# DLRM tower on one core: the last gathered group of the second tile in two parts, a hot product ahead of a wait, and the output products of three tiles at the end

## What was changed

Three things are changed. Of tile 1's last group, the last two fields get a semaphore of their own; VectorE turns the first four fields when they have landed and the last two when those have, and ScalarE copies each part when it is turned. The third hot product stands ahead of the wait for the last turned weights on TensorE's queue. At the end, the output products of tiles 4 to 6 are moved from ahead of the last tile's second dense layer to behind it, after those of tiles 0 to 3.

```diff
--- before.py
+++ after.py
@@ -22,6 +22,8 @@
 MB = MS + BS
 GROUPS = (range(0, M0), range(M0, B0), range(B0, B0 + BH), range(B0 + BH, FIELDS))
 LATE = range(1, len(GROUPS))
+
+LAST1 = FIELDS - 2
 
 HOT = range(0, M0)
 
@@ -328,6 +330,7 @@
         ids_loaded = [sem(f"ids_loaded{t}") for t in range(2)]
         gathered = [[sem(f"gathered{t}_{n}") for n in range(len(GROUPS))] for t in range(2)]
         late_gathered = [[sem(f"late_gathered{t}_{n}") for n in range(len(GROUPS))] for t in range(2)]
+        last_gathered, r_feats_made = sem("last_gathered"), sem("r_feats_made")
         gather_started = sem("gather_started")
         ident_zeroed, ident_made = sem("ident_zeroed"), sem("ident_made")
         s1_steps = sem("s1_steps")
@@ -522,6 +525,8 @@
                 for n, fields in enumerate((first, *GROUPS[1:])):
                     done = (late_gathered if late else gathered)[t % 2][n]
                     for f in late_fields(t, n) if late else fields:
+                        if t == 1 and f >= LAST1:
+                            done = last_gathered
                         pool.indirect_dma_start(
                             rows[t % 2][:, f * K:(f + 1) * K], None, tables[f],
                             bass.IndirectOffsetOnAxis(ap=idx[t % 2][:, f:f + 1], axis=0),
@@ -610,6 +615,12 @@
                                              warm_row_sb[0:size, c:c + 1], None, ALU.is_equal)
                 last.then_inc(warm_ready, 1)
 
+            def turn(t, fs):
+                fk = slice(fs.start * K, fs.stop * K)
+                dve.transpose(feats[:, :, fs].rearrange("p r f -> p f r"),
+                              rows[t % 2][:, fk].rearrange("p (f k) -> p f k", k=K))
+                return dve.transpose(feats_ps[:, fs, :].rearrange("p f r -> p (f r)"), rows[t % 2][:, fk])
+
             def transpose(g, t, n, late=False, first=0):
 
                 fs = slice(max(GROUPS[n].start, first), GROUPS[n].stop)
@@ -620,10 +631,7 @@
                     dve.wait_ge(gathered[t % 2][n], 16 * (fs.stop - fs.start))
                 else:
                     dve.wait_ge(gathered[t % 2][n], (g + (t // 2 + 1)) * (16 * len(GROUPS[n])))
-                fk = slice(fs.start * K, fs.stop * K)
-                dve.transpose(feats[:, :, fs].rearrange("p r f -> p f r"),
-                              rows[t % 2][:, fk].rearrange("p (f k) -> p f k", k=K))
-                dve.transpose(feats_ps[:, fs, :].rearrange("p f r -> p (f r)"), rows[t % 2][:, fk]).then_inc(feats_made[n], 1)
+                turn(t, fs).then_inc(feats_made[n], 1)
 
             def ones_by(to, row, f0, n):
                 return dve.tensor_copy(to[:, :, row:row + n], feats_ps[:, f0:f0 + n, :].rearrange("p f r -> p r f"))
@@ -708,7 +716,14 @@
                 first_rows_of_b()
 
             def early_r(t):
-                transpose(0, t, 3)
+                if t:
+
+                    for fs, there in ((slice(GROUPS[3].start, LAST1), gathered[t][3]),
+                                      (slice(LAST1, FIELDS), last_gathered)):
+                        dve.wait_ge(there, 16 * (fs.stop - fs.start))
+                        turn(t, fs).then_inc(feats_made[3] if fs.stop == FIELDS else r_feats_made, 1)
+                else:
+                    transpose(0, t, 3)
                 feats_there(0, t, 3)
                 last_rows_of_b()
 
@@ -1068,8 +1083,8 @@
                     last = pe.transpose(banks[0:n, TURN_BANKS[k % 3], i * H:(i + 1) * H], weights, ident[:, :])
                 last.then_inc(turn_made, 1)
 
+            hot(2)
             pe.wait_ge(turn_kept, TURNS)
-            hot(2)
 
             pe.wait_ge(hot_kept, 2)
             z2_first(0, 0, start=True)
@@ -1097,8 +1112,6 @@
                 pe.matmul(banks[:, bank, 0:P], wt1_z[:, 1, m * P:(m + 1) * P], z_sb[:, 1, :],
                           start=False, stop=True).then_inc(last_h1_made, 1)
             pe.wait_ge(h2_kept, TILES - 1)
-            for c in range(TOP2 // P):
-                outputs(c, range(Q, TILES - 1))
             for c in range(TOP1 // P):
                 pe.wait_ge(last_h1_kept[c], 1)
                 for m, bank in enumerate(H2_BANKS):
@@ -1107,8 +1120,9 @@
                     if c == TOP1 // P - 1:
                         last.then_inc(last_h2_made, 1)
 
-            for c in range(TOP2 // P):
-                outputs(c, range(Q))
+            for tiles in (range(Q), range(Q, TILES - 1)):
+                for c in range(TOP2 // P):
+                    outputs(c, tiles)
             for c in range(TOP2 // P):
                 pe.wait_ge(last_h2_kept[c], 1)
                 last = outputs(c, (TILES - 1,))
@@ -1132,6 +1146,9 @@
             def columns(g, t, n, lo, hi):
 
                 act.wait_ge(feats_made[n], g * 2 + (t + 1))
+                return copy_columns(lo, hi)
+
+            def copy_columns(lo, hi):
                 for q in range(Q):
                     part = slice(q * K, (q + 1) * K)
                     last = act.activation(blocks[part, :, q, 1 + lo:1 + hi], feats[part, :, lo:hi], ACT.Copy)
@@ -1232,7 +1249,9 @@
             keep_hot(1)
             keep_hot(2)
             first_columns(0, 1)
-            last_columns(0, 1)
+            act.wait_ge(r_feats_made, 1)
+            copy_columns(B0 + BH, LAST1)
+            columns(0, 1, 3, LAST1, FIELDS).then_inc(blocks_made, 1)
             keep_z(0, 0)
             tile(0, 1, first=True)
             for t in range(HOT0, TILES - 1):
```

## The program it belongs to

```python
e = jnp.stack([tbl_0[ids[:, 0]], ..., tbl_25[ids[:, 25]]], axis=1)   # 1024 x 26 x 32
x1 = einsum('bik,bjk,hij->bhk', e, e, W1) + b1                       # 128 x 26 x 26 weights
x2 = einsum('bik,bjk,hij->bhk', x1, e, W2) + b2                      # 128 x 128 x 26 weights
z = jnp.sum(jnp.concatenate([x1, x2], axis=1), axis=-1)              # 1024 x 256
h = jnp.concatenate([z, dense_ctx], axis=1)                          # + 16
h = jnp.maximum(h @ W_top1 + b_top1, 0.0)                            # 512
h = jnp.maximum(h @ W_top2 + b_top2, 0.0)                            # 256
y = h @ W_top3                                                       # 1024 x 1
```

## Baseline

| what | value |
|---|---|
| time, median of 3 runs | 242.6 us (241.69 to 242.78) |
| time of the profiled execution | 243.41 us |
| its span | 241.6 us |
| TensorE busy (PE) | 223.0 us, 92% of the span |
| VectorE (DVE) busy | 158.3 us, 66% |
| GpSimd (POOL) busy | 154.1 us, 64% |
| ScalarE (ACT) busy | 126.1 us, 52% |
| chain that ended last | PE 63%, POOL 21%, issue 7%, DMA 5%, ACT 2% |

### Profiler output for the unedited kernel

The page is one execution under the profiler, slowest core; times in us unless marked ns, Lnnn a source line. Parts: engine busy times, 40 slices in busy tenths (PEclk is TensorE's granted clock), DMA queues, the critical chain, the costliest instruction groups (busy, mean ns, idle before and its releaser), DMA issues.

```text
span 241.6 us, 9269 instructions
## 1 busy us (share of the span) xinstructions
PE 223.0 (92%) x4107; PEld 199.5 (83%) x4107; DVE 158.3 (66%) x438; ACT 126.1 (52%) x236; POOL 154.1 (64%) x162
## 2 busy tenths in 40 slices
PE   0699989877897999999999999999999999999995
PEld 0266548777697788999999999999999999999994
DVE  6979699999938999993792099059319707911001
ACT  0277765458655503662674376258439626735221
POOL 5777777787777777777777777777777774000000
PEclk9999999999999999999999999999999999999999
DMA  6960463223460341312130213213122221210200
GB/s 129 341 211 15 107 201 90 70 53 61 96 174 16 69 115 25 74 20 58 21 81 14 64 26 69 54 24 78 32 47 46 46 61 18 62 38 15 61 4 1
DMA packets 15043, 16.80 MB, mean 70 GB/s; under 512 B 4977, under 2 KB 12866, under 8 KB 15003
## 3 DMA queue, kind: packets, MB, share of 16 engines
q1 hardware_dynamic: 10043, 13.66, 20.8%
q0 software_dynamic: 4960, 2.55, 7.2%
HBM read 10.51 MB, written 0.00 MB: 44 GB/s over the span
## 4 chain that ended last, share of the span: by engine, by line
PE 63%; POOL 21%; issue 7%; DMA 5%; ACT 2%; DVE 0%; SPq 0%; POOLq 0%
POOL rows L525 21%; PE banks L927 19%; PE banks L918 13%; PE banks L910 12%; PE banks L966 4%; PE banks L992 4%; PE banks L958 3%; PE banks L959 3%; DMA sums<-sums 2%; DMA rows<-in_tbl,idx 2%; PE banks L948 1%; ACT sums L1165 1%; PE banks L1105 1%; PE banks L1003 1%; DMA idx<-in_ids 1%
## 5 line engine op out<-in xcount | busy, mean ns | idle before, releaser
L525 POOL DMA_INDIRECT rows<-in_tbl,idx x155 | 152.5, 984 | 48.0 <-issue 46.3
L1165 ACT ACTIVATE sums<-banks 75x504 f32<-75x504 f32 (+2 forms) x72 | 49.8, 702 | 39.5 <-PE banks L918 24.8
L927 PE MATMUL banks<-sums,wr_mem 115*128 115x128 f32 (+3 forms) x496 | 60.4, 278 | 0.2
L927 PEld LDWEIGHTS banks<-sums,wr_mem 115*128 115x128 f32 (+3 forms) x496 | 57.2, 192 | 1.3 <-issue 0.3
L1137 ACT ACTIVATE blocks<-feats 32x640 f32<-32x640 f32 (+1 forms) x64 | 36.3, 568 | 12.8 <-DVE banks L626 12.0
L743 DVE TENSOR_TENSOR h_sb<-banks,h_dense 128x512 f32<-128x512 f32 x7 | 4.8, 689 | 52.8 <-PE banks L959 52.8
L910 PE MATMUL banks<-blocks,pairs 128*75 128x72 f32 x512 | 36.1, 230 | 2.5 <-ACT blocks L1137 2.5
L918 PE MATMUL banks<-blocks,pairs 64*59 64x54 f32 (+1 forms) x2048 | 36.8, 219 | 1.7 <-issue 1.2
L910 PEld LDWEIGHTS banks<-blocks,pairs 128*75 128x75 f32 x512 | 35.4, 148 | 3.5 <-issue 2.0
L918 PEld LDWEIGHTS banks<-blocks,pairs 64*59 64x59 f32 (+1 forms) x2048 | 33.6, 132 | 5.0 <-issue 2.5
L643 DVE TENSOR_TENSOR pairs<-banks,feats 128x512 f32<-128x512 f32 (+3 forms) x32 | 33.8, 1056 | 0.0
(11 more groups left out here) (81 smaller groups left out, 219.5 us busy)
## 6 DMA issues: line engine op xcount, KB each, us to landing
rows<-in_tbl,idx POOLq DMA_INDIRECT x155, 4.1
sums<-sums SPq DMA_DIRECT2D x8, 216.0 KB
hot_tables<-in_tbl SPq DMA_DIRECT2D x8, 125.0 KB
sums<-sums SPq DMA_DIRECT2D x8, 120.0 KB
wr_mem<-in_w_t SPq DMA_DIRECT2D x1, 896.0 KB, 8.3
wr_mem<-in_w_t SPq DMA_DIRECT2D x1, 768.0 KB, 6.2
hot_idx<-in_hot_ids SPq DMA_DIRECT2D x2, 384.0 KB, 5.6
sums<-sums SPq DMA_DIRECT2D x8, 90.0 KB
```

The lines of the kernel that those rows point to most:

```text
L525: pool.indirect_dma_start(rows[t % 2][:, f * K:(f + 1) * K], None, tables[f], bass.IndirectOffsetOnAxis(ap=idx[t % 2][:, f:f + 1], axis=0) ...
L927: last = pe.matmul(z_ps[:, 1, :], wr[0:n, unit, :], sums[0:n, unit, :], start=(start and unit == units[0]), stop=(unit == Z2_LAST[-1]))
L1165: act.activation(sums[0:ROWS[c], UNIT0[c]:UNIT0[c] + COLS[c], :].rearrange("w c (h n) -> w h c n", h=HALVES)[:, :, :, r0 * QH:(r0 + n) * Q ...
```

## Forecast, written ahead of the run

The prediction took TensorE as nearly always busy from tile 1 on, with tile 1's start bound by its last gather. It summed 0.83 - 0.1 + 0.3 to about 1.0 us less: 241.6 us, range 240.9 to 242.4.

## Timing with the edit

Run time stayed within half a per cent, down by 0.39%.

| kernel | median | runs |
|---|---|---|
| before | 242.57 us (241.08 to 243.27) | 20 |
| after | 241.28 us (240.68 to 245.03) | 20 |

The ratio of after to before is 0.9961, with a 95% interval of 0.9945 to 0.9978: about 0.95 us faster (0.53 to 1.33). The profiled execution of after took 242.51 us with a span of 240.7 us, against 241.6 us for the span of before. Busy times hardly moved: TensorE 222.5 us, VectorE 158.8, ScalarE 127.1, GpSimd 153.5.

What follows compares the result with a forecast made beforehand.

Steps and rivals of the forecast that it cites:

- 0.83 us from the split of tile 1's last group: At tile 1's start: after the last landing, the transpose pair takes 0.40 us less and the four copies 0.43 less.
- 0.1 us given back: At tile 1's start: VectorE, which makes one-hot factors next, gets only 0.40 us earlier, so 0.1 us was allowed as lost.
- 0.3 us from the moved outputs: At the end: second dense layer starts about 0.5 us earlier; twelve products fall behind it, so 0.3 us is counted.
- The split's step: Before tile 1: first four fields are handled while VectorE (4.71 us) and ScalarE (3.70 us) idle, leaving 64 columns after the last landing.
- Its sizes: At tile 1's start, for 64 columns: transpose pair about 0.44 us instead of 0.84, four copies 1.13 instead of 1.56.
- The earlier hot product gives nothing: Before tile 1: no gain from the earlier hot product, as TensorE then only idles longer before the same copies.
- the end moves by all that tile 1's start gains: From tile 1 on TensorE is nearly always busy, so the end moves by tile 1's start gain plus the tail's after tile 7.

## Review

### Why the total was right and the split was not

The forecast was 241.6 us, about 1.0 us less than before, made of 0.83 us from the split of tile 1's last group, 0.1 us given back, and 0.3 us from the moved outputs. Measured was 241.28 us, a ratio of 0.9961 (0.9945 to 0.9978), about 0.95 us less, and 0.9957 (0.9939 to 0.9975) when repeated. The total was right, but its two terms were not: by the traces the end gained 0.6 us and the split on average cost 0.2 us. That two errors of opposite sign and some drift of the gathers came out at the forecast sum is luck.

**The main cause is the move of the outputs, and its term was mis-sized: 0.6 us, not 0.3.** In each trace with the moved outputs, 3.75 or 3.76 us pass from the start of the second half of the last tile's first dense layer to the last weight load of an output product; in each trace with the old order it is 4.37 or 4.38, so 0.63 us more. To the end of the span it is 6.70 or 6.71 us in the five traces with the move and 7.27 or 7.28 in the five without: 0.57 us. Before, twelve output products (0.32 us) and gaps of 0.12 and 0.23 us stood between the two dense layers on TensorE's queue. With them moved, the second dense layer begins 1.01 us after that start instead of 1.64.

I had seen 0.5 us of this and took 0.2 off, as I held that the products would lie partly on the tail again. They cost nothing there: 32 products behind the second dense layer take the 1.05 us that 20 took. The lines of before (L1097 is the second half of the first dense layer, L972 the output products, L1256 ScalarE's copy of the results), then those of after:

```profile
234.33 0.97 PEld L1097 LDWEIGHTS banks<-z_sb,wt_z 128*128 128x128 f32 x8
...
237.95 1.05 PE L972 MATMUL banks<-one_hot,vectors_sb 128*1 128x128 f32 x20
...
239.04 0.38 ACT L1256 ACTIVATE one_hot<-banks 128x256 f32<-128x256 f32 x1 [0.84 <-PE banks L972]
```

```profile
237.00 1.05 PE L987 MATMUL banks<-one_hot,vectors_sb 128*1 128x128 f32 x32
...
238.13 0.38 ACT L1275 ACTIVATE one_hot<-banks 128x256 f32<-128x256 f32 x1 [0.89 <-PE banks L987]
```

The single starts in the two traces show how. In after, four products start in every 0.11 us, from 237.00 to 237.78. Before, the first sixteen did so too, but the last four, those of the last tile, started alone, at 238.40, 238.51, 238.62 and 238.73. In after, the product that waits for ScalarE's part of the second dense layer, the first of the last tile, starts at 237.45, in the fifth of the eight groups. So the twelve moved products run beside the last tile's four. That they fill a wait for VectorE's step is not shown: that step ends 0.30 us before the last weight load in both orders, but TensorE's weight loads stand idle for no more than 0.03 us at a time there.

The times bear this out less sharply than the traces. Three pairs of kernels differ by the move alone; with it the ratio went from 1 to 1.0005 by itself, from 1.0016 to 0.9986 with the earlier hot product, and from 0.9998 to 0.9957 with that and the split: on average 0.0022 less, or 0.5 us. The first of these speaks against it: its interval (0.9983 to 1.0027) leaves no room for 0.6 us, although its trace has the shorter end. In the traces the stretch between tile 1's start and the last dense layers varies from 158.0 to 159.0 us; whether that hid the gain in those runs is not shown.

**The split's step failed: I held that the first four fields are turned and copied while the engines wait for the last field.** I had read from the trace that VectorE idles for 4.71 us and ScalarE for 3.70 us before the last landing, and took it that the first four fields land well inside that time. They do not. In the four traces with the split and its eight copies, the last gather of the first part went out at 65.5 to 65.7 us, while the DMA engines were 0.73 to 0.84 busy (64 to 70 us, after the change), and landed 5.2 to 6.1 us later; the last field's went out 2.5 us behind it, and landed after 3.1 to 3.9 us, when the engines were nearly free. So in three of these traces both parts were there within 0.4 us of each other, and in the fourth within 0.9 us. Most of the traffic of that time are two loads of 384 KB of ids for the one-hot matrices, under way from 63.8 to 71.2 us; that they hold the gathers back was not tested. The Trainium skill, "DMA: Bandwidth & Descriptors", section "Two DMAs through the same engine are not ordered", says that nothing orders DMAs across the 16 engines, and that only the completion semaphore tells of a landing. The trace of after agrees: of the 32 counts of the last two gathers' semaphore (16 a gather), 30 were in before the first part's last count came at 71.58, though the first part's last gather was issued 1.25 and 2.50 us earlier.

**What it then costs is the copies.** Eight small copies took 2.50 us back to back where four took 1.56. They start behind the first part's transposes, and the last field was there before their first half was done. So TensorE began tile 1 3.40 or 3.41 us after the start of the first part's transposes in all five traces with the eight copies, whenever the last field landed; in the four traces without the split it is 2.65 or 2.66 us after the only ones. By these numbers I estimate that the split gains only when the last field lands more than 0.75 us after the others (3.40 - 2.65), and the forecast 0.83 us only from about 1.6 us on. Measured between the two landings were 0.36, 0.36, 0.36 and 0.93 us. Counted from the last field's landing, TensorE began after 2.9 us on average in the four traces with the whole split (3.1, 3.1, 3.1, 2.5), and after 2.7 us in all four without it: the split lost about 0.2 us of its own on average where I forecast a gain of 0.83. Its sizes were right (the last four copies took about 1.1 us, the pair of 64-column transposes 0.4 to 0.5); what failed was that only these stand behind the landing. The Trainium skill, "ScalarE: Activation LUTs", section "What ACT_TABLE_LOAD costs", gives an instruction with immediate scale and bias 186 ns beside 0.833 ns an element. By that a copy of 64 columns would take 0.24 us and one of 192 columns 0.35 (estimates); the traces have 0.26 to 0.31 us and 0.37 to 0.42, somewhat more. With the copies left whole the ratio was 0.9963 (0.9933 to 0.9994), much like that of the whole change (0.9961 and 0.9957), so nothing shows that early copies pay.

**The earlier hot product gives nothing**, as forecast: alone the kernel took 242.52 us, ratio 1.0016 (0.999 to 1.0042). TensorE idled 1.43 us for ScalarE's copies, where it had idled 1.63, and not longer as I had said. The 0.1 us that I allowed for VectorE's later work can't be told apart from the wobble of the traces.

**What stays open.** The move accounts for about 0.6 of the 0.95 us. The rest is within the uncertainty of the times and has no cause that was shown. In the two profiles the span is 0.9 us shorter: 0.57 us of that lie in the end, and 0.33 us in where the last dense layers began (234.00 instead of 234.33). Tile 1 had begun 0.88 us earlier, so more than half of that was lost on the way, and why is not shown; that the end moves by all that tile 1's start gains did not hold in this pair. The whole change was 0.3% faster than the same with the split undone, with an uncertainty as large. All traces of kernels with the split have tile 1's last gather issued at about 68.0 to 68.2 us, or 68.9 with the copies whole, and those without at 68.5 to 69.0. Single gathers take up to 2.1 us instead of 0.94 before that point, and which ones differs from run to run; that the split moves this is not shown.

### What to carry to other kernels

Work that nobody needs yet does not belong between two steps of the chain that ends last: look for a place behind them where it runs beside work that must be done anyway, and count its cost there from the trace. Before a batch is split to overlap its head with the landing of its tail, read when each piece lands, not only how long the engines idle; a wait for all pieces on one semaphore hides whether they come one by one or together. And count what the extra instructions cost when the pieces do come together: here the head's own extra copies made a new shortest path of 3.40 us, where the whole batch had taken 2.65.

### What the runs showed that was not expected

DMAs issued 2.5 us apart landed less than 0.4 us apart: 65.61 us with a landing at 71.58, and 68.11 with one at 71.94, with the DMA engines 0.73 to 0.84 busy from 64 to 70 us. And a landing can hang on one count of its semaphore, of which each gather gives 16: in the trace of before, 95 of the 96 counts for tile 1's last six gathers were in at 72.03 us, and the last came at 73.22, just ahead of the transposes at 73.25. Why that one is late is not shown. The start of tile 1 moves by itself, too: it lay between 74.29 and 76.47 us in the traces, by how long single gathers took on GpSimd and how long the last one took to land, which is more than the whole change is worth; a saving under 1 us had to be read from a fixed stretch of the trace, and the runs of a kernel could only bear it out in number.
